# Last layer's self attention: zero-padded rotary keys, one product per head pair, output products among the turns

### What does this kernel compute?

```python
def _L3_attn_ref(x, W_kvd, b_kvd, W_ku, b_ku, W_vu, b_vu, W_kr, b_kr, W_qd, b_qd, W_qu, b_qu, W_qr, b_qr, W_o, b_o):
    B, S, HID = (2, 512, 512)
    NH, HD, RD = (16, 128, 64)
    KVC, QC = (128, 384)
    ...
    kv_c = x @ W_kvd + b_kvd
    keys_c = heads(kv_c @ W_ku + b_ku, HD)
    values = heads(kv_c @ W_vu + b_vu, HD)
    keys_r = _apply_rope(heads(kv_c @ W_kr + b_kr, RD))
    q_c = x @ W_qd + b_qd
    queries_c = heads(q_c @ W_qu + b_qu, HD)
    queries_r = _apply_rope(heads(q_c @ W_qr + b_qr, RD))
    q = jnp.concatenate([queries_c, queries_r], axis=-1)
    k = jnp.concatenate([keys_c, keys_r], axis=-1)
    scale = 1.0 / np.sqrt(HD + RD)
    scores = jnp.einsum('bhqd,bhkd->bhqk', q, k) * scale
    causal = jnp.triu(jnp.ones((s, s), dtype=bool), k=1)
    scores = jnp.where(causal[None, None], jnp.float32(-1000000000.0), scores)
    probs = jax.nn.softmax(scores, axis=-1)
    ctx = jnp.einsum('bhqk,bhkd->bhqd', probs, values)
    ctx = ctx.transpose(0, 2, 1, 3).reshape(b, s, NH * HD)
    return ctx @ W_o + b_o
```

### What does the change do?

- The rotated keys lie in a tile padded with zeros, so that the keys of two heads stand side by side and one product over 128 rows, twice as wide, gives the rotary part of a head pair. GpSimd writes the zeros, VectorE copies the keys.
- One mask product serves a quad instead of a head. Scores are announced by quad, and quads are four heads in a row.
- The latents go to four banks and are copied one by one. The rotated parts are turned between the two halves of the keys; the values come after the keys and go to other banks.
- The addition of the output bias to x moves to the front of VectorE's work in this stage, with its wait for the bias.
- Scores, turns, head products and output products are interleaved.

```diff
...
-    krT, qrT = L.sb("krT", [P, H // 2, S]), L.sb("qrT", [P, H // 2, S])
+    krZ, qrT = L.sb("krZ", [P, H // 2, 2, S]), L.sb("qrT", [P, H // 2, S])
...
         norm_rows(dve, g, 0, xn[:], s["xn"])
         x = g.x[:, 0, :]
+        dve.wait_ge(s["bo_in"], 16)
+        dve.wait_ge(s["xn"], 1)
+        link(dve.tensor_tensor(x, x, bo[:], ALU.add))
...
+        for n in range(2):
+            dve.wait_ge(s["rot_turned"], 2 * n + 1)
+            for b in range(2):
+                rows = slice(R * b, R * b + R)
+                ins = dve.tensor_copy(krZ[rows, 4 * n:4 * n + 4, b, :], quad(KEY_TURNS[n])[rows])
+            ins.then_inc(s["kr_in"], 1)
...
-        dve.wait_ge(s["bo_in"], 16)
-        link(dve.tensor_tensor(x, x, bo[:], ALU.add))
+            dve.tensor_tensor(v[:, cols], bank[SECOND[n]][0:S, :], bvu[:, cols], ALU.add).then_inc(s["values_in"], 1)
 
         def maxima(n):
             hs = slice(4 * n, 4 * n + 4)
-            dve.wait_ge(s["scores"], n // 2 + 1)
+            dve.wait_ge(s["scores"], n + 1)
...
+        pool.wait_ge(s["rstd"], 1)
+        for b in range(2):
+            rows = slice(R * (1 - b), R * (1 - b) + R)
+            pool.memset(krZ[rows, :, b, :], 0.0).then_inc(s["zeroed"], 1)
...
-        rows_matmul(pe, bank[1][:, 0:S], wkvd, xnT)
+        rows_matmul(pe, bank[LATENTS[0]][:, 0:S], wkvd, xnT).then_inc(s["lat"], 1)
         for c in range(QK):
-            ins = rows_matmul(pe, bank[1][:, (1 + c) * S:(2 + c) * S], wqd[:, :, c * P:(c + 1) * P], xnT)
-        ins.then_inc(s["lat"], 1)
+            rows_matmul(pe, bank[LATENTS[1 + c]][:, 0:S], wqd[:, :, c * P:(c + 1) * P], xnT).then_inc(s["lat"], 1)
         pe.wait_ge(s["lat_in"], 1)
         for n in range(2):
             ins = pe.matmul(bank[RAW[0][n]][0:S, :], lat[:, 0, :], wkr[:, n * 512:(n + 1) * 512], start=True, stop=True)
         ins.then_inc(s["rot_raw"], 1)
+        pe.wait_ge(s["lat_in"], 1 + QK)
...
-        for hd in range(H):
-            if hd % 8 == 0:
-
-                pe.wait_ge(s["rot_read"], hd // 8 + 1)
-            ins = pe.matmul(bank[SECOND[hd // 4]][:, (hd % 4) * S:(hd % 4 + 1) * S], wku[:, hd * HD:(hd + 1) * HD], lat[:, 0, :],
-                            start=True, stop=True)
-            if hd % 4 == 3:
-                ins.then_inc(s["keys"], 1)
-        for n in range(QUADS):
-            pe.wait_ge(s["queries_in"], n + 1)
-            pe.matmul(bank[FIRST[n]][0:S, :], lat[:, 0, :], wvu[:, n * 512:(n + 1) * 512], start=True, stop=True).then_inc(s["values"], 1)
-        for j in range(2):
-            pe.wait_ge(s["rot_done"], j + 1)
-            for n in range(2):
-                pe.wait_ge(s["keys_in"], 2 * j + n + 1)
+        def keys(pair):
+
+            pe.wait_ge(s["rot_read"], pair + 1)
+            for hd in range(8 * pair, 8 * pair + 8):
+                ins = pe.matmul(bank[SECOND[hd // 4]][:, (hd % 4) * S:(hd % 4 + 1) * S], wku[:, hd * HD:(hd + 1) * HD], lat[:, 0, :],
+                                start=True, stop=True)
+                if hd % 4 == 3:
+                    ins.then_inc(s["keys"], 1)
+
+        keys(0)
+        for n in range(2):
+            for j, at in enumerate((KEY_TURNS[n], QUERY_TURNS[n])):
+                pe.wait_ge(s["rot_done"], j + 1)
+                pe.wait_ge(s["queries_in"], 2 * n + j + 1)
                 for k in range(4 * n, 4 * n + 4):
-                    ins = pe.transpose(bank[RAW[j][n]][:, (k % 4) * S:(k % 4 + 1) * S],
+                    ins = pe.transpose(bank[at][:, (k % 4) * S:(k % 4 + 1) * S],
                                        rot[j][:, 2 * k:2 * k + 2, :, :].rearrange("p h b e -> p (h b e)"), g.ident[0:S, 0:S])
                 ins.then_inc(s["rot_turned"], 1)
-
-        pe.wait_ge(s["rot_in"], 4)
-        for pair in range(2):
-            pe.wait_ge(s["values_in"], 2 * pair + 2)
+        keys(1)
+        for n in range(QUADS):
+            pe.wait_ge(s["keys_in"], n + 1)
+            pe.matmul(bank[SECOND[n]][0:S, :], lat[:, 0, :], wvu[:, n * 512:(n + 1) * 512], start=True, stop=True).then_inc(s["values"], 1)
+
+        pe.wait_ge(s["zeroed"], 2)
+        early = g.early16[:].unsqueeze(1).broadcast_to([S, 4, S])
+
+        def scores(n):
+
+            pe.wait_ge(s["kr_in"], n // 2 + 1)
+            pe.wait_ge(s["qr_in"], n // 2 + 1)
+            out = bank[FIRST[n]][0:S, 0:4 * S]
+            pe.matmul(out, g.ident16[0:S, 0:S], early, start=True, stop=False)
             for k in range(4):
-                for n in (2 * pair, 2 * pair + 1):
-                    hd = heads_of[n][k]
-                    out = bank[FIRST[n]][0:S, k * S:(k + 1) * S]
-                    rows = slice(R * (hd % 2), R * (hd % 2) + R)
-                    pe.matmul(out, g.ident16[0:S, 0:S], g.early16[:], start=True, stop=False)
-                    pe.matmul(out, qT[:, hd, :], kT[:, hd, :], start=False, stop=False)
-                    ins = pe.matmul(out, qrT[rows, hd // 2, :], krT[rows, hd // 2, :], start=False, stop=True)
+                pe.matmul(out[:, k * S:(k + 1) * S], qT[:, 4 * n + k, :], kT[:, 4 * n + k, :], start=False, stop=False)
+            for k in range(2):
+                ins = pe.matmul(out[:, 2 * k * S:(2 * k + 2) * S], qrT[:, 2 * n + k, :],
+                                krZ[:, 2 * n + k, :, :].rearrange("p b t -> p (b t)"), start=False, stop=k == 1)
             ins.then_inc(s["scores"], 1)
...
-        turn(0)
-        for n in range(1, QUADS):
-            turn(n)
-            heads(n - 1)
-        heads(QUADS - 1)
-        pe.wait_ge(g.weight_in["l3a_wo"], g.weight_all["l3a_wo"])
-        for n in range(QUADS):
+        def output(n):
+
             pe.wait_ge(s["oT"], n + 1)
             for k in range(4):
-                hd = heads_of[n][k]
-                ins = pe.matmul(bank[SECOND[0]][0:S, :], oT[:, hd, :], wo[:, hd, :], start=(n, k) == (0, 0), stop=(n, k) == (QUADS - 1, 3))
-        ins.then_inc(s["y"], 1)
+                hd = 4 * n + k
+                ins = pe.matmul(bank[SECOND[0]][0:S, :], oT[:, hd, :], wo[:, hd, :], start=hd == 0, stop=hd == H - 1)
+            return ins
+
+        scores(0)
+        scores(1)
+        scores(2)
+        turn(0)
+        scores(3)
+        turn(1)
+        heads(0)
+        turn(2)
+        heads(1)
+        pe.wait_ge(g.weight_in["l3a_wo"], g.weight_all["l3a_wo"])
+        output(0)
+        turn(3)
+        heads(2)
+        output(1)
+        heads(3)
+        output(2)
+        output(3).then_inc(s["y"], 1)
...
-        for j, tile in enumerate((krT, qrT)):
-            for n in range(2):
-                act.wait_ge(s["rot_turned"], 2 * j + n + 1)
-                act.copy(tile[:, 4 * n:4 * n + 4, :].rearrange("p k t -> p (k t)"), bank[RAW[j][n]][:, 0:4 * S]).then_inc(s["rot_in"], 1)
+            act.wait_ge(s["lat"], c + 1)
+            act.activation(lat[:, c, :], bank[LATENTS[c]][:, 0:S], ACT.Identity, bias=bcol[:, c:c + 1]).then_inc(s["lat_in"], 1)
+
+        def with_bias(n, tile, banks, first, raw, done):
+            act.wait_ge(s[raw], n + 1)
+            for k in range(4):
+                hd = 4 * n + k
+                ins = act.activation(tile[:, hd, :], bank[banks[n]][:, k * S:(k + 1) * S], ACT.Identity, bias=bcol[:, first + hd:first + hd + 1])
+            ins.then_inc(s[done], 1)
+
+        def rotary_queries(n):
+            act.wait_ge(s["rot_turned"], 2 * n + 2)
+            act.copy(qrT[:, 4 * n:4 * n + 4, :].rearrange("p k t -> p (k t)"), bank[QUERY_TURNS[n]][:, 0:4 * S]).then_inc(s["qr_in"], 1)
+
+        for n in range(QUADS):
+            with_bias(n, qT, FIRST, 1 + QK + H, "queries", "queries_in")
+        with_bias(0, kT, SECOND, 1 + QK, "keys", "keys_in")
+        with_bias(1, kT, SECOND, 1 + QK, "keys", "keys_in")
+        rotary_queries(0)
+        with_bias(2, kT, SECOND, 1 + QK, "keys", "keys_in")
+        with_bias(3, kT, SECOND, 1 + QK, "keys", "keys_in")
+        rotary_queries(1)
...
```

More of the change, by code:

```diff
@@ L2187, in l3_attn @@
     g.l3_places = {"xn": xn, "xnT": xnT, "four": qT, "v": rot[0], "e": e}
-    s = L.sems("bo_in var rstd xn xn_turned xnT lat lat_in rot_raw rot_read rot_done rot_turned rot_in queries queries_in keys keys_in "
+    s = L.sems("bo_in zeroed var rstd xn xn_turned xnT lat lat_in rot_raw rot_read rot_done rot_turned kr_in qr_in queries queries_in keys keys_in "
                "values values_in scores maxima exps probs e_turned eT heads oT y x_done stats dve_link")
@@ L2193, in l3_attn @@
     FIRST, SECOND = (6, 7, 0, 1), (2, 3, 4, 5)
-    heads_of = [[8 * (n // 2) + n % 2 + 2 * k for k in range(4)] for n in range(QUADS)]
+    LATENTS = (1, 6, 7, 0)
+    KEY_TURNS, QUERY_TURNS = (FIRST[0], FIRST[2]), (FIRST[1], FIRST[3])
     def quad(n):
@@ L2227, in vector @@
             dve.wait_ge(s["values"], n + 1)
-            dve.tensor_tensor(v[:, cols], bank[FIRST[n]][0:S, :], bvu[:, cols], ALU.add).then_inc(s["values_in"], 1)
-        dve.wait_ge(s["bo_in"], 16)
-        link(dve.tensor_tensor(x, x, bo[:], ALU.add))
```

(19 more changed lines are left out.)

### Where does the old version spend its time?

One profiled execution on the slowest core, in us unless ns is written; L12 is line 12 of the kernel. 1 busy time (PEld: TensorE's weight loads), 2 busy tenths in 40 slices (PEclk: granted clock), 3 DMA queues, 4 the chain that ended last, 5 costly groups with the idle time before them and its releaser, 6 DMA issues. The chain is left out here.

```text
span 630.3 us, 6995 instructions; the slowest of 8 cores (617.9 to 630.3 us)
## 1 busy us (share of the span) xinstructions
PE 530.0 (84%) x2610; PEld 320.9 (51%) x2610; DVE 352.6 (56%) x677; ACT 275.2 (44%) x429; POOL 114.3 (18%) x51
## 2 busy tenths in 40 slices
PE   1895996999989799796435897897999879999896
PEld 0362452444458456565223456474666349675652
DVE  5969999998626469983487157355440134230113
ACT  3718670678567338586776013032332013232110
POOL 0533005500000063063113000099100000000000
PEclk9998887999989887667556685895999899759998
DMA  8660000004014399103002999577700493900000
GB/s 241 233 198 37 4 1 1 6 2 135 1 35 151 102 338 340 54 10 116 28 1 72 283 237 348 165 253 259 194 0 1 151 339 147 345 4 0 1 0 15
DMA packets 12690, 76.39 MB, mean 121 GB/s; under 512 B 4369, under 2 KB 5129, under 8 KB 8016
## 3 DMA queue, kind: packets, MB, share of 16 engines
q1 hardware_dynamic: 12240, 75.83, 37.5%
q10 hardware_dynamic: 416, 0.12, 0.1%
HBM read 75.51 MB, written 0.43 MB: 120 GB/s over the span
## 5 line engine op out<-in xcount | busy, mean ns | idle before, releaser
L116 POOL TENSOR_TENSOR row_rstd<-row_rstd,const_mhalf 112x1 f32<-112x1 f32 x12 | 6.6, 549 | 353.4 <-DVE row_rstd L124 353.4
L790 PE MATMUL psum<-weights,l0f_ident 128*128 128x512 bf16 x225 | 55.8, 398 | 10.1 <-DVE weights L639 10.1
L639 DVE TENSOR_SCALAR weights<-weights 128x1024 bf16<-128x1024 bf16 (+1 forms) x115 | 46.8, 471 | 2.7 <-PE psum L790 2.2
L869 ACT ACTIVATE l0f_signs<-weights,l0f_threshold 128x1024 bf16<-128x1024 bf16 (+1 forms) x45 | 45.6, 1100 | 3.6 <-PE psum L783 3.6
L869 ACT ACTIVATE weights<-weights,l0f_threshold 128x1024 bf16<-128x1024 bf16 x40 | 42.5, 1148 | 3.0 <-POOL weights L584 3.0
L790 PEld LDWEIGHTS psum<-weights,l0f_ident 128*128 128x128 bf16 x225 | 22.6, 102 | 40.1 <-DVE weights L639 13.4
L584 POOL TENSOR_TENSOR weights<-weights,l0f_rscale 128x1024 bf16<-128x1024 bf16 (+1 forms) x16 | 33.6, 2121 | 31.6 <-DVE l0f_rscale L662 31.6
L783 PE MATMUL psum<-l0f_signs,l0f_half_step 128*128 128x512 bf16 x85 | 23.9, 425 | 13.3 <-ACT l0f_signs L869 13.3
L1938 POOL TENSOR_TENSOR weights<-weights 128x2048 f32<-128x2048 f32 x7 | 31.7, 4535 | 10.6 <-DMA weights<-in_l2f_factors 10.1
L579 ACT COPY weights<-psum 128x512 bf16<-128x512 bf16 x33 | 25.7, 853 | 10.4 <-PE psum L568 10.4
L1302 ACT ACTIVATE weights<-weights,round_bias,l1t_rmean 128x2048 f32<-128x2048 f32 x12 | 24.4, 2084 | 7.7 <-DVE l1t_rmean L1317 7.7
(11 more groups left out here) (485 smaller groups left out, 1098.3 us busy)
## 6 DMA issues: line engine op xcount, KB each, us to landing
weights<-in_l2f_factors SPq DMA_DIRECT2D x8, 1024.0 KB, 7.4
weights<-in_l1f_gate SPq DMA_DIRECT2D x1, 4096.0 KB, 18.3
weights<-in_l1f_up SPq DMA_DIRECT2D x1, 4096.0 KB, 30.1
weights<-in_l1f_down SPq DMA_DIRECT2D x1, 4096.0 KB, 25.2
weights<-in_l2x_wo SPq DMA_DIRECT2D x1, 4096.0 KB, 30.1
weights<-in_l3a_wo SPq DMA_DIRECT2D x1, 4096.0 KB, 20.6
weights<-in_l0a_w SPq DMA_DIRECT2D x1, 3104.0 KB, 17.7
weights<-in_l2a_w SPq DMA_DIRECT2D x1, 3072.0 KB, 12.7
```

The source lines that it names most:

```text
L639: dve.tensor_scalar(step[made % SLOTS][:, 0:width_of(q)].rearrange("p (k e) -> p k e", e=BLOCK), raw_blocks[:, blocks_of(q), :], least[k], ...
L790: ins = pe.matmul(code_sum[q % 2][:, c:c + 512], ident16[:], step[made % SLOTS][:, c:c + 512], start=False, stop=last)
L869: act.activation(sign[made % SIGN_SLOTS][:, 0:width_of(q)], raw_blocks[:, blocks_of(q), :].rearrange("p k e -> p (k e)"), ACT.Sign, bias=t ...
```

### What were the times without the change?

| what | us |
|---|---|
| time, median of 3 runs | 635.59 |
| profiled execution, span of the slowest core (core 7) | 630.3 |
| spans of the other cores | 617.9 to 630.3 |
| PE busy over the span of core 7 | 530.0 |
| core 7: first score product starts | 542.2 |
| core 7: the output products, from, to | 572.5, 586.2 |
| core 7: the 16 keys; the 4 values; a group of 4 turns of rotated parts (median 0.258 for a turn, overlapping) | 3.57; 3.44; 0.4 |
| core 1: first score product starts | 537.3 |
| core 1: the last output product starts (592 ns) | 571.8 |

### What happened to the run time?

The edit saved 1.2% of the run time.

The kernel after takes 628.87 us, the median of 5 runs (621.84 to 666.5), against 635.59 us of before (now 5 runs, with the same median). The ratio is 0.9884, with a 95% interval of 0.9844 to 0.9925, so it is 4.8 to 9.9 us faster. In some runs of any kernel the cores of one die show a lower clock and take longer; such runs (here 631.97 and 666.5 us) are in the median, but not in a ratio. The profiled execution has a span of 620.0 us instead of 630.3 us.

What follows compares the result with a forecast made beforehand. It took the last self attention as bound by the matrix engine on the profiled core. Of 5.6 us gained (8 at full clock), 3.4 are given back: net 2 to 5 of 635.6, so 632.5 us, range 623 to 639.

Steps and rivals of the forecast that it cites:

- the sum behind it: Last self attention: 5.6 us gained, or 8 at full clock, less 3.4 given back; net 2 to 5 of 635.6 us.
- The price of the products: Scores: twelve mask products go, a paired rotary product costs one old one; sixteen heads lose about 5.2 us at full clock.
- The bias wait: Front: bias lands at 527.8 us, rotary chains run late, matrix engine stops 5 us; scores start near 545.6, not 542.2.
- the earlier latents and copies: Front: earlier latents and rotary copies would give 2 us more, but won't because the bias addition stands first on VectorE.
- The clock: Scores: six of eight cores ran 20 us at half clock; moving or sparing that gives up to 10 us, range only.
- a tail of 38.5 us: First score to last output takes 38.5 instead of 44.1 us with the half clock of core 7.
- my figure for full clock (27): First score to last output takes some 27 us instead of 35.1 at full clock (core 1).
- 5.6 us for products and waits together: Tail at core 7's half clock: gain of 5.6 us, from 44.1 to 38.5, before 3.4 us are given back.
- The other side: Keys, values, output products: the new 5 us stop brings longer half clock on every core; 6 us more, about 641; slower by over 1%: 0.09.
- The order of the tail: Tail: scores by quad start the softmax earlier and output products fill the waits of the turns, about 2 us.

### Why was the prediction right in its time, and wrong in the sum behind it?

In what follows the stage is the last layer's self attention, from the first raw rotary product to the addition of the result to x. Its front ends, and its tail begins, with the first score product. Figures without a core are medians of the 8 cores.

**The main cause.** The change makes the kernel faster because the score products became cheaper and ran at full clock, and its one part with the largest effect is that the rotary products run over all 128 rows instead of 64. Put alone into the kernel before, this shortened the stage from 71.0 to 57.4 us, more than the whole change, which came to 60.8 us, and the kernel took 0.9876 of before (0.9818 to 0.9934), as the whole change did (0.9884). It acts twice. A head's three score products cost 0.05 + 0.24 + 0.20 us instead of 0.19 + 0.24 + 0.37, which is 5 us over 16 heads. And the scores no longer run at half clock, which six of eight cores had done for over 20 us, at a cost of 8.7 us (tail 43.8 us against 35.1 on a core that kept its clock). This second part can't be put down to the full rows alone: with the new order of the work, but the old score products over 64 rows and the bias addition late, the scores ran at full clock as well, and the stage took 61.8 us. Putting the new score products into that kernel, announced by quad, made it 52.9 us. So they are worth some 9 us there, and either of the two, full rows or new order, frees the clock.

**The price of the products: right in size, wrong in its reason.** I forecast that the scores lose 5.2 us at full clock, because twelve mask products go and pairs share a rotary product. It measured (0.80 - 0.435) x 16 = 5.8 us. But it isn't the number of products: with a mask and a rotary product per head again, all over full rows, the tail grew by 0.8 us only. The one mask of a quad costs 0.19 us, about four single ones of 0.05, and a paired rotary product 0.38 us, about two of 0.20. My guess that it would cost what one old one did (0.37) came true only because the old one was dear, so that the sum came out near is luck. A mask behind a 64-row product took 0.19 us and one behind a 128-row product 0.05 us. The Trainium skill, "TensorEngine Tiling (Array Packing)", section "Key Properties", states that changing the tiling mode, not just the tile, drains the engine. The trace agrees as far as it can: every head of before switched from 64 rows to more and back, and 0.31 us a head went with the switch, but a drain has no row of its own.

**The bias wait: right, and dearer than I said.** I forecast that the bias addition at the front of VectorE delays the rotary chains until the load has landed, and stops the matrix engine for 5 us, so that the scores start 3.4 us later. The load landed 18.0 us after its issue on core 4, the matrix engine stopped for 4.7 us there, and the front grew by 6.7 us. I put the clock behind the stop at nothing: it was at its lower level for some 7 us, from up to 2 us before the end of the stop on (half as long on one core), and turns and keys took 2.5 us longer. With only the bias addition put back behind the values the stage took 52.9 instead of 60.8 us, and the kernel 0.974 (0.9644 to 0.9837) of before, where the whole change reached 0.9884. So the moved addition gives away 7.9 us. Without it the earlier latents and copies made the front 1.1 us shorter, where I had forecast 2.

**The clock: the step that failed.** I took the lower clock of the scores as a thing that would stay, with a tail of 38.5 us, and put its loss into the range only. The tail was 26.8 us on all 8 cores, which is my figure for full clock (27). With it the stage became 10.2 us shorter and not 2 to 5. The figure of 38.5 us was wrong in itself too. At half clock a head of before cost 0.27 + 0.47 + 0.64 us:

```profile
544.94 0.27 PE psum L2314
545.21 0.47 PE psum L2315 x2
545.67 0.64 PE psum L2316 x2
```

Twelve masks and half of the rotary products are 12 x 0.27 + 8 x 0.64 = 8.4 us at that price, where I had taken off 5.6 us for products and waits together. That the predicted 632.5 us lies only 3.6 us from the measured 628.87 is luck in part: two errors, the front dearer by 3.3 us and the tail shorter than the one I reckoned with, worked against each other, and the time fell by less than the stage.

A window of the kernel before in the scores (core 7) and one of the kernel after in its scores (core 4) show the difference in the clock, which is the number behind the last bracket (start and end, length, busy time of PE, PEld, DVE, ACT and POOL, granted clock, DMA share, GB/s):

```profile
550.00:560.00 10.00, 10.00 (x37) 7.09 (x36) 2.29 (x6) 2.80 (x16) 0.00 (x0) 0.50 0.16 64
```

```profile
550.00:560.00 10.00, 9.52 (x76) 8.68 (x75) 6.07 (x17) 7.05 (x36) 0.00 (x0) 1.00 0.23 94
```

In these traces, one execution of each kernel, the long half clock of the scores showed itself only where two things came together: the matrix engine had just waited (0.8 us in the kernel before), and 64-row products followed. With the old products but no wait before them, the scores ran at full clock on all cores. With the wait but full rows, and the copies of the keys shared by ScalarE and VectorE, seven of eight cores kept full clock through scores and softmax; with all these copies on VectorE, and so a longer wait (1.8 us), each core had only a short drop. With wait and old products together, but a stop of 1.9 to 6.2 us further ahead, two of eight cores had the 20 us again. The two things are not enough by themselves either: two cores of the kernel before had both and kept full clock. The Trainium skill, "TensorE: Matmul & The Clock Gate", section "What's actually happening", states that the clock follows how busy the matrix engine has been. That agrees with the stops seen here: with each one of 3.1 to 6.2 us came a stretch at half clock. It does not explain the 20 us by itself, in which the engine was busy (10.00 of 10 us in the window above) and the clock stayed at 0.50. Why 64-row products hold the clock down on most cores, where full-row products at the same place let it rise, stays open.

**The other side.** My way to a slower kernel was that the new stop brings the half clock on every core and keeps it through keys, values and output products. It did bring it on every core, but it was over before the scores. With such a stop put into the kernel before, which kept its old products, and the bias addition at the front, the time did rise, by 0.64% (0.25 to 1.03).

**The order of the tail.** Scores by quad and output products between the turns were to fill about 2 us of waits. With the old order put back, four cores took 1.5 us longer (28.3 against 26.8 us) and four took 2.7 to 3.2 us, with a short drop of the clock behind the scores.

The sum of the stage, from before: 71.0 - 13.6 (full rows alone) - 0.8 (fewer products) - 2.1 (order) - 1.1 (front at full speed, 27.2 to 26.1) + 7.9 (bias wait) = 61.3 us, against 60.8 measured. The terms come from different kernels, and taken in another order they would differ: the 13.6 us hold the freed clock, which the new order frees too. The time of the change fell by 7.4 us (ratio 0.9884, interval 4.8 to 9.9 us) and not by 10.2. In the kernels with full rows alone the two slowest cores lost 4 to 7 us behind the stage at a granted clock of 0.81. The profiled run of the change shows no such stretch in its last layer, and its span did fall by 10.3 us. The three runs behind the ratio lie 7 us apart (621.84, 624.1, 628.87), so the missing 3 us may be chance, which is not shown.

### What carries over to other kernels?

A 64-row product between 128-row products is paid for by its neighbours too (0.14 us of the 0.31 us a head here were in the mask product behind it): look at what the products on either side cost, and try zero rows to fill it up before you count how many products can be saved. When an addition or a copy is moved to the front of an engine's order, look up when its operand lands: everything behind it on that engine waits as well, here for a load that was issued 3 us behind one of 4 MB and landed 18.0 us later. Treat the granted clock of a stretch as part of the sum, and read it on each core, since it can be worth more than the work that is saved: here 8.7 us against 5.8.

### What was not expected of the hardware?

- The mask product fell from 0.19 to 0.05 us, as the chain of waits counts it, with nothing changed in it, only the row count of the product before it (64 to 128). One trace with 64-row products has both prices, 0.05 us for the first mask, which follows a product over 128 rows, and 0.19 us for the next.
- With a stop of the matrix engine of 4.2 to 4.7 us in the kernel after came some 7 us at half clock on seven cores and 3.4 us on the eighth. The half clock began 0.2 to 2 us before the stop ended.
- The half clock in the scores of the kernel before lasted 23.9 us on each of its six cores, though the matrix engine had no longer wait in it than 0.7 us.
- A granted clock of 0.81 stood for 40 us and more on cores 0 and 1, from the output products of the last self attention nearly to the end, with short stretches lower, in both kernels that had full rows alone, while cores 2 and 3 of the same die mostly showed 1.00 at that time. The Trainium skill, "TensorE: Matmul & The Clock Gate", Part 1, describes a limit of 13/16 that takes a whole die once three of its cores are busy. The level agrees with the trace, the reach does not: here it held two cores of four. The same level stands in the middle of the kernel, between 220 and 385 us, for 83 to 93 us in all, in the kernel before on cores 2 to 7 and in the kernel after on cores 0, 1 and 4 to 7. In all nine traces the cores that have it come in pairs (0 and 1, 2 and 3, 4 and 5, 6 and 7). It is not part of the change, but the slowest core of every trace has it: with the bias addition late the pair that had it had spans of 610.9 and 611.1 us, the other six 600.0 to 607.6. Cores 1 and 2 of the kernel before:

```profile
240.00:260.00 20.00, 19.41 (x51) 9.29 (x49) 19.90 (x4) 11.74 (x23) 3.53 (x1) 1.00 0.66 229
```

```profile
240.00:260.00 20.00, 19.94 (x53) 10.78 (x51) 19.90 (x4) 11.49 (x21) 2.19 (x1) 0.80 0.70 237
```
